# Dealing the preparation steps of the next 512 tokens anew over the 32 slots of a piece

### What does this kernel compute?

```python
h = _layernorm(x, axis=-1) * (1 + ca) + sa                 # x: 4 x 1024 x 256
zxbcdt = hidden_states @ W_in                              # z 4096, x 4096, B 128, C 128, dt 64
xbc = _causal_conv1d(xbc, conv_w, conv_b)                  # 4 taps, then silu
dt = jax.nn.softplus(dt + dt_bias)
y = _ssd(x, dt, A, Bm, Cm, CHUNK)                          # chunks of 128 tokens, 64 heads
y = y + D[None, None, :, None] * x
yg = y * _silu(z)
rms = jax.lax.rsqrt(jnp.mean(ygr * ygr, axis=-1, keepdims=True) + EPS)
x = x + ga * ((ygr * rms) * norm_w) @ W_out
```

### What does the change do?

The preparation steps are bound to other slots on all four engines, and their order in the step lists follows. VectorE gets a fourth place for steps in each group (`slot(n + 3)`). The normalisation `xh` becomes four steps of one chunk each, as does `normed` of the piece before. The transposition of B (`bt`) goes last. ScalarE's silu of B and C and the logarithm stand behind the fourth z tile's silu instead of between the third and the fourth. The load of `x_ln` is issued half a piece earlier, and some stores move.

```diff
-PE_STEPS = ["ht0", "ht1", "dt", "b", "c", "gram", "bt", "cs", "last", "ct", "pt0", "pt1"]
+PE_STEPS = ["ht0", "ht1", "dt", "b", "c", "gram", "cs", "last", "pt0", "pt1", "ct", "bt"]
...
-                    if u == 0 and sc + 1 < NSUP:
-                        load_xln(sc + 1)
+                    if u == 12 and sc + 2 < NSUP:
+                        load_xln(sc + 2)
...
-                now = {8: "ht0", 9: "ht1", 10: "dt", 12: "b", 13: "c", 16: "gram", 17: "bt", 20: "cs", 21: "last", 22: "ct",
-                       24: "pt0", 25: "pt1"}
+                now = {8: "ht0", 9: "ht1", 10: "dt", 12: "b", 13: "c", 17: "gram", 18: "cs", 20: "last", 21: "pt0", 22: "pt1",
+                       24: "ct", 25: "bt"}
...
-                now = {9: ["hh0"], 10: ["hh1"], 12: ["ex", "rawb", "tb"], 13: ["rawc", "tc"], 17: ["bt"], 22: ["ecs", "decays"]}
+                now = {9: ["hh0"], 10: ["hh1"], 12: ["ex", "rawb", "tb"], 13: ["rawc", "tc"], 21: ["decays"], 24: ["ecs"], 25: ["bt"]}
...
                 silu_z(k, 3)
+                silu_bc(k - 1)
                 tap(k + 1, 0)
...
                 silu_z(k + 1, 1)
                 silu_z(k + 1, 2)
-                silu_bc(k)
                 wz_high(k + 2)
...
-                now = {2: ("st0", "st3"), 4: ("ag0", "ve"), 6: ("xh", "xh"), 8: ("h0", "h0"), 9: ("h1", "h1"), 10: ("raw", "edge"),
-                       12: ("u", "den"), 13: ("b0", "b2"), 14: ("c0", "c2"), 16: ("gram", "rec"), 18: ("dt", "floor"),
-                       20: ("cs", "r"), 21: ("lg0", "mid"), 22: ("pa1", "pa2"), 24: ("t0", "dtdec"), 25: ("t1", "t1")}
+                now = {0: ("st0", "st1"), 1: ("st2", "st3"), 2: ("ag0", "ve"), 5: ("xh0", "xh1"), 6: ("xh2", "xh3"),
+                       8: ("h0", "h0"), 9: ("h1", "h1"), 10: ("raw", "abs"), 11: ("edge", "edge"), 12: ("u", "zz"),
+                       13: ("b0", "b2"), 14: ("den", "rec"), 15: ("c0", "c2"), 17: ("gram", "floor"), 18: ("cs", "pa0"),
+                       19: ("r", "pa2"), 20: ("lg0", "lg1"), 21: ("t0", "t0"), 22: ("t1", "dtdec")}
...
-                if u == 8 and sc > 0:
-                    normed(sc - 1)
+                if u in (8, 9, 11, 14) and sc > 0:
+                    normed(sc - 1, (8, 9, 11, 14).index(u))
...
                 scaled_out(n + 3)
+                slot(n + 3)
                 conv(k + 1, 3, 1)
...
-                if u == 9 and sc > 0:
+                if u == 18 and sc > 0:
                     residual(sc - 1)
-                now = {9: ["hl0"], 10: ["hl1"], 17: ["l0", "l1", "l2"]}
+                now = {9: ["hl0"], 10: ["hl1"], 16: ["l0", "l1", "l2"]}
```

More of the change, by code:

```diff
@@ L46 @@
 DA_FLOOR = -87.4
-PE_STEPS = ["ht0", "ht1", "dt", "b", "c", "gram", "bt", "cs", "last", "ct", "pt0", "pt1"]
[L50 to L53, removed]
+PE_STEPS = ["ht0", "ht1", "dt", "b", "c", "gram", "cs", "last", "pt0", "pt1", "ct", "bt"]
+DVE_STEPS = ["st0", "st1", "st2", "st3", "ag0", "ag1", "ag2", "ag3", "ve", "xh0", "xh1", "xh2", "xh3", "h0", "h1", "raw", "abs",
+             "edge", "u", "zz", "b0", "b1", "b2", "den", "rec", "c0", "c1", "c2", "gram", "dt", "da", "floor", "cs", "hi", "pa0",
+             "r", "mid", "pa1", "pa2", "lg0", "lg1", "t0", "t1", "dtdec"]
+ACT_STEPS = ["hh0", "hh1", "ex", "rawb", "tb", "rawc", "tc", "sb", "sc", "ln", "decays", "ecs", "bt"]
 POOL_STEPS = ["rstd", "hl0", "hl1", "l0", "l1", "l2"]
@@ L357, in _ @@
             load_wx(1)
-            store_ecs(0)
             store_parts(0)
@@ L361, in _ @@
             load_rows(0)
+            store_ecs(0)
+            load_xln(1)
             load_rows(1)
@@ L384, in _ @@
                         load_wz(k + 2)
-                    if u == 0 and sc + 1 < NSUP:
-                        load_xln(sc + 1)
+                    if u == 12 and sc + 2 < NSUP:
+                        load_xln(sc + 2)
                     if u == 1 and sc >= 1:
                         load_res(sc - 1)
-                    if u == 12 and sc >= 1:
+                    if u == 20 and sc >= 1:
                         store_mid(sc - 1)
                     if u == 24 and sc + 1 < NSUP:
+                        store_parts(sc + 1)
+                    if u == 26 and sc + 1 < NSUP:
                         store_ecs(sc + 1)
-                    if u == 26 and sc + 1 < NSUP:
-                        store_parts(sc + 1)
             load_res(NSUP - 1)
@@ L489, in free_s @@
                 if n < 0:
-                    pe.wait_ge(*dve_pro(0, "t1"))
+                    pe.wait_ge(*act_pro(0, "bt"))
                 elif not is_last_chunk(n):
@@ L499, in taken @@
                 use = {8: (dve_pro, "h0"), 9: (dve_pro, "h1"), 10: (dve_pro, "raw"), 12: (act_pro, "rawb"), 13: (act_pro, "rawc"),
-                       16: (dve_pro, "gram"), 17: (act_pro, "bt"), 20: (dve_pro, "cs"), 21: (dve_pro, "lg1"), 22: (act_pro, "ecs"),
-                       24: (dve_pro, "t0"), 25: (dve_pro, "t1")}
+                       17: (dve_pro, "gram"), 18: (dve_pro, "cs"), 20: (dve_pro, "lg1"), 21: (dve_pro, "t0"), 22: (dve_pro, "t1"),
+                       24: (act_pro, "ecs"), 25: (act_pro, "bt")}
                 if u == 5 and sc > 0:
@@ L624, in h_turn @@
                 def h_turn(k):
-                    pe.wait_ge(*dve_pro(sc, "xh"))
+                    pe.wait_ge(*dve_pro(sc, "xh3"))
                     for c in range(CH):
@@ L696, in _ @@
             before = {"ht1": (dve_pro, "h0"), "dt": (dve_pro, "h1"), "b": (dve_pro, "raw"), "c": (act_pro, "rawb"),
-                      "gram": (act_pro, "rawc"), "bt": (dve_pro, "gram"), "cs": (act_pro, "bt"), "last": (dve_pro, "cs"),
-                      "ct": (dve_pro, "lg1"), "pt0": (act_pro, "ecs"), "pt1": (dve_pro, "t0")}
+                      "gram": (act_pro, "rawc"), "cs": (dve_pro, "gram"), "last": (dve_pro, "cs"), "pt0": (dve_pro, "lg1"),
+                      "pt1": (dve_pro, "t0"), "ct": (dve_pro, "t1"), "bt": (act_pro, "ecs")}
             for name in PE_STEPS:
@@ L1095, in pro @@
                     step(v.tensor_scalar(veps[:, :], mv[:, :, 1], EPS, None, ALU.add))
-                elif name == "xh":
+                elif name in ("xh0", "xh1", "xh2", "xh3"):
+                    c = int(name[2])
                     v.wait_ge(*pool_pro(sc, "rstd"))
-                    for c in range(CH):
-                        ins = v.tensor_scalar(x_ln[:, c, :], x_ln[:, c, :], mv[:, c, 0:1], rstd[:, c:c + 1], ALU.subtract, ALU.mult)
-                    step(ins)
+                    step(v.tensor_scalar(x_ln[:, c, :], x_ln[:, c, :], mv[:, c, 0:1], rstd[:, c:c + 1], ALU.subtract, ALU.mult))
                 elif name in ("h0", "h1"):
@@ L1200, in gate_rows @@
                     v.wait_ge(gate_chain, n)
-            pro_at(0, "st0", "xh")
+            pro_at(0, "st0", "xh3")
             v.wait_ge(ld_const, N_CONST)
@@ L1216, in _ @@
             v.wait_ge(mod_done, 1)
-            pro_at(0, "h0", "t1")
+            pro_at(0, "h0", "dtdec")
             def turned(n):
@@ L1334, in mean_square, with normed @@
                 v.tensor_scalar(ssq[:, :], bs[:, 0:CH], 1.0 / DI, EPS, ALU.mult, ALU.add).then_inc(d_ssq, 1)
-            def normed(sc):
+            def normed(sc, c):
                 v.wait_ge(p_rms, sc + 1)
                 v.wait_ge(a_acc, 2 * (sc + 1))
[L1339 to L1342, removed]
+                v.scalar_tensor_tensor(out=x_mid[:, c, :], in0=x_mid[:, c, :], scalar=rms[:, c:c + 1],
+                                       in1=ga_row[:, sc // 2, :], op0=ALU.mult, op1=ALU.mult).then_inc(d_mid, 1)
             for k in range(-3, NIT + 1):
@@ L1389, in _ @@
             mean_square(NSUP - 1)
-            normed(NSUP - 1)
+            for c in range(CH):
+                normed(NSUP - 1, c)
             v.wait_ge(p_mid, NSUP)
@@ L1731, in residual @@
             def residual(sc):
-                pool.wait_ge(d_mid, sc + 1)
+                pool.wait_ge(d_mid, CH * (sc + 1))
                 pool.wait_ge(ld_res, 16 * (sc + 1))
```

### What did one profiled run look like?

One profiled execution on the slowest core, in us unless ns is written; L12 is line 12 of the kernel. 1 busy time (PEld: TensorE's weight loads), 2 busy tenths in 40 slices (PEclk: granted clock), 3 DMA queues, 4 the chain that ended last, 5 costly groups with the idle time before them and its releaser, 6 DMA issues.

```text
span 3561.6 us, 61489 instructions
## 1 busy us (share of the span) xinstructions
PE 3215.8 (90%) x21120; PEld 2593.2 (73%) x21120; DVE 2555.3 (72%) x5449; ACT 1789.9 (50%) x3075; POOL 1622.7 (46%) x1564
## 2 busy tenths in 40 slices
PE   5888998998999899899989989999679999999999
PEld 3666676676676676667667666767479899989999
DVE  5778777887877877787877778777555555555554
ACT  2555555565565556556555655656443333333333
POOL 1455544455545445545544544554563232323333
PEclk7999999999999999999999999999889999999999
DMA  2222322222222222223222222222400000000000
GB/s 71 87 68 73 89 66 76 74 76 70 65 85 76 64 77 79 61 68 87 72 69 72 78 61 69 84 76 76 152 1 13 8 13 8 14 8 13 8 13 7
DMA packets 204376, 207.02 MB, mean 58 GB/s; under 512 B 21760, under 2 KB 160704, under 8 KB 203296
## 3 DMA queue, kind: packets, MB, share of 16 engines
q1 hardware_dynamic: 204064, 202.95, 19.3%
HBM read 187.69 MB, written 15.20 MB: 57 GB/s over the span
## 4 chain that ended last, share of the span: by engine, by line
PE 55%; DVE 26%; issue 9%; ACT 4%; POOL 3%; DMA 1%; SPq 0%; DVEq 0%; ACTq 0%; POOLq 0%
PE bank L609 8%; PE bank L771 6%; PE bank L772 6%; PE bank L773 6%; PE bank L450 5%; DVE x_t L1309 5%; PE bank L452 4%; PE bank L451 4%; PE bank L572 4%; PE bank L553 4%; PE bank L523 2%; DVE mix L1250 2%; DVE x_t L1289 2%; PE bank L592 2%; DVE dtx L1228 2%
## 5 line engine op out<-in xcount | busy, mean ns | idle before, releaser
L1309 DVE SCALAR_TENSOR_TENSOR x_t<-bank,cw,x_t 128x511 f32<-128x511 f32 (+2 forms) x768 | 572.2, 745 | 95.2 <-ACT x_t L896 85.0
L1779 POOL TENSOR_TENSOR hid_lo<-hid,hid_hi 128x256 fp32r<-128x256 f32 x384 | 284.7, 741 | 643.8 <-ACT hid_hi L1032 643.8
L1672 POOL TENSOR_TENSOR z_t<-z_t,x_t 128x512 f32<-128x512 f32 x256 | 333.6, 1303 | 462.4 <-DVE x_t L1289 462.4
L912 ACT ACTIVATE bank<-bank 128x512 f32<-128x512 f32 x512 | 282.3, 581 | 456.3 <-PE bank L537 455.0
L609 PE MATMUL bank<-wout,z_t 128*128 128x256 f32 x2048 | 500.3, 388 | 2.6 <-POOL z_t L1672 2.6
L771 PE MATMUL bank<-h_hi,wgu_hi 128*128 128x256 f32 x1536 | 443.0, 288 | 10.4 <-issue 10.4
L1042 ACT ACTIVATE hid<-bank 128x256 f32<-128x256 f32 x384 | 147.1, 383 | 595.3 <-PE bank L773 595.1
L772 PE MATMUL bank<-h_lo,wgu_hi 128*128 128x256 f32 x1536 | 436.9, 284 | 0.0
L609 PEld LDWEIGHTS bank<-wout,z_t 128*128 128x128 f32 x2048 | 385.0, 193 | 70.5 <-issue 11.0
L773 PE MATMUL bank<-h_hi,wgu_lo 128*128 128x256 f32 x1536 | 435.5, 283 | 0.0
L1530 DVE TENSOR_TENSOR hid<-hid,bank 128x256 f32<-128x256 f32 x384 | 161.6, 421 | 351.5 <-PE bank L773 300.0
(11 more groups left out here) (214 smaller groups left out, 7699.9 us busy)
## 6 DMA issues: line engine op xcount, KB each, us to landing
grow<-exp_cs SPq DMA_DIRECT2D x448, 128.0 KB, 3.7
wx_raw<-in_w_in SPq DMA_DIRECT2D x64, 512.0 KB, 4.2
wz_raw<-in_w_in SPq DMA_DIRECT2D x64, 512.0 KB, 4.0
wout<-w_out_norm SPq DMA_DIRECT2D x56, 512.0 KB, 3.4
wgu_raw<-in_wgu SPq DMA_DIRECT2D x4, 1536.0 KB, 14.0
x_ln<-in_x SPq DMA_DIRECT2D x8, 512.0 KB, 4.7
wout<-in_w_out SPq DMA_DIRECT2D x8, 512.0 KB, 4.0
rows_m<-cs_parts SPq DMA_DIRECT2D x256, 6.0 KB
```

What stands on the lines that cost most here:

```text
L1309: v.scalar_tensor_tensor(out=at[:, shift:SUP], in0=bp[:, 0:SUP - shift], scalar=cw[:, GT * g + i, HALO - shift:HALO - shift + 1], in1=at[: ...
L1672: pool.tensor_tensor(z_t[:, k % 2, :, at], z_t[:, k % 2, :, at], x_t[:, k % 2, :, at], ALU.mult).then_inc(p_gate, 1)
L1779: pool.tensor_tensor(hid_lo[:, m % HIDS, :], hid[:, m % 3, :], hid_hi[:, m % HIDS, :].bitcast(F32), ALU.subtract).then_inc(ff_lo, 1)
```

### How fast was the old version?

| what | before |
|---|---|
| time, median of 3 (lowest to highest) | 3555.38 us (3550.29 to 3567.24) |
| profiled execution: its time / its span | 3563.45 us / 3561.6 us |
| TensorE (PE) busy | 3215.8 us, 90% |
| VectorE (DVE) busy | 2555.3 us, 72% |
| ScalarE (ACT) busy | 1789.9 us, 50% |
| GpSimd (POOL) busy | 1622.7 us, 46% |
| chain that ended last, by engine | PE 55%, DVE 26%, issue 9%, ACT 4%, POOL 3% |

### What did the forecast say?

TensorE and VectorE were taken to set the pace in turn in the Mamba stage. Fewer waits, 1.5 us a piece, about 10 us in all, gave 3555 - 10 = 3545 us, range 3490 to 3590 us.

### Faster or slower?

Change in run time: +0.55%.

The kernel became slower: 3579.27 us (median of 8 runs, 3576.63 to 3579.85) against 3559.72 us (8 runs, 3550.29 to 3567.24); the ratio is 1.0055, 95% interval 1.0042 to 1.0067, about 20 us. The 3555.38 us of the kernel before given at the start were the median of the first three of its 8 runs.

The account below looks back on a forecast made before the run.

Parts of the forecast that it names:

- the side that had been given a chance of 0.24: Whole kernel: slower by over 0.5%, chance 0.24; faster by over 0.5% had 0.41, within 0.5% had 0.35.
- Reading the path: Mamba stage: TensorE and VectorE alternate in setting the pace; preparation adds about 35 us a piece, 247 us over seven.
- A better dealing gives a little back, 1.5 us a piece, from fewer waits: Each piece's preparation: silu no longer behind the logarithm, steps farther from what they wait for; about 10 us in all.
- The change removes hardly any work: VectorE's preparation steps: work is moved between groups, emptying groups 5 and 6 and filling group 3, with hardly any removed.
- group 3 grows from 6 to 11 us of steps while groups 1, 4 and 5 shrink by as much: VectorE's steps in a piece: group 3 goes from some 6 to some 11 us, groups 1, 4 and 5 shrink equally.
- Where a step's time passes one to one, moving it changes nothing: Chain of waits in a piece: where step time passes fully into the chain, shifting it between groups gains 0 us.
- Seven microseconds ahead of the first z tile hold bank bp: Group 3, strongest slower case: TensorE waits 3 us more a piece than it gains elsewhere, ending at 3576 us.

### Why was the prediction wrong?

**The outcome and its cause.** The change made the kernel 20 us slower (3579.27 against 3559.72 us, ratio 1.0055), where 10 us faster was forecast. The time lies inside the forecast range of 3490 to 3590 us, on the side that had been given a chance of 0.24. Each part was added alone to the kernel before. The first half of VectorE's new dealing (layer norm, normalisation and dt's first steps in slots 0 to 11, with GpSimd's residual addition moved from slot 9 to slot 18) took 18 us more (ratio 1.0056, interval 1.0035 to 1.0078), moving ScalarE's silu of B and C and the logarithm 11 us more (1.0030, 1.0020 to 1.0039), and the second half of the dealing (slots 12 to 22) nothing (1.0004, 0.9993 to 1.0016). So, counted on the kernel before, the main cause is the first half; it also costs some 13 us when the second half is already there (1.0041 with both halves). The second cause is ScalarE's move. The parts don't add up, 29 us alone against 20 us together, and they depend on each other: in the changed kernel, moving only the denominator and the reciprocal from slot 14 to slot 16 gave 16 of the 20 us back (1.0011, 0.9998 to 1.0023), although the first half and ScalarE's move stayed in. So the 20 us belong to the combination, and what a part costs depends on the others. The first half as the largest part is shown by these runs; which of its steps costs the time is not.

**Reading the path: right.** The prediction said that TensorE and VectorE take turns, that a piece costs some 35 us more than eight groups without steps, and that rearranging can at best close the gaps of TensorE. The group without steps that was read stayed at 34.0 us, and in the mean of pieces 1 to 6 all but 0.5 us of the differences lie in groups 0 to 6.

**"A better dealing gives a little back, 1.5 us a piece, from fewer waits": the step that failed.** It rested on the fourth z tile's silu no longer standing behind the logarithm and on steps standing farther from what they wait for. TensorE's wait for that silu, 1.64 us, did go. But ScalarE's silu of B and C, table load and logarithm now stand ahead of the next x tile's tap, which starts 3.25 us after that silu instead of 0.49 us, and TensorE waits 3.46 us in one piece for what hangs on the tap, where it had waited 1.64 and 1.17 us. Behind this wait its products ran at the lower clock, 2.04 us for eight that had taken 1.13 us. This is so in every second piece; in the others a wait of 1.82 us became one of 2.35 us and the clock held. The move alone cost 11 us. The prediction saw the wait in front of the moved work and not the engine's next instruction behind it.

**"The change removes hardly any work", and group 3 grows from 6 to 11 us of steps while groups 1, 4 and 5 shrink by as much: mis-sized.** The count took the steps' lengths as fixed. In piece 3 VectorE's steps fell from 32.5 to 29.3 us in all. Those of slots 14 to 17, which the prediction counts as group 3, grew from 5.5 to 8.0 us, and those of slots 6 to 9 and 18 to 25 fell by 6.7 us together. In the first half alone they grew instead: the normalisation in four steps took 27.2 us over the kernel instead of 18.4 us, 1.3 us more a piece, and in the profiled executions a piece grew by the same 1.3 us. That the one comes from the other is not shown by a run.

**"Where a step's time passes one to one, moving it changes nothing": wrong.** VectorE's work of a piece fell from 247.7 to 244.8 us and the piece grew by 1.9 us. Groups 2, 5 and 6 lost 6.2 us of VectorE work together and shrank by 4.6 us; groups 0, 1, 3 and 4 gained 3.3 us of it and grew by 7.1 us. The price of a microsecond depends on its place.

**"Seven microseconds ahead of the first z tile hold bank bp", the way to the slower side: borne out in the changed kernel, and not as a price of that place.** It gave 3576 us, near the measured time. The steps there took 5.7 us, and the wait of 2.70 us is there in each of pieces 1 to 6, with a granted clock of 0.50 to 0.64 over the 4.8 us behind it. Taking denominator and reciprocal away from it in the changed kernel gave 16 us back, 2.3 us a piece; the z tile still waited 1.8 to 2.3 us, but the wait of 1.3 to 1.8 us for the scaled output just ahead was gone. Yet the same denominator and reciprocal put there in the kernel before made it 9 us faster (0.9976, 0.9964 to 0.9987), although TensorE's wait there grew to 3.3 to 3.8 us, and the whole second half with the very wait of 2.70 us cost nothing. So what this place costs depends on what else is in the neighbouring slots, and that 3576 us came so near is in part chance.

**The parts that the prediction left out.** The prediction counted only VectorE's and ScalarE's steps. GpSimd's residual addition (2.39 us), moved from slot 9 to slot 18, stood in the diff, and the engine was only 46% busy; in the rows it delays ScalarE's tap of group 5 by way of the gate product, and VectorE waits 0.84 us longer there.

**What stays open.** The profiled executions of the kernel before and of the one with the first half are 9 us apart (3563.45 and 3572.52 us) and not 18 us, as the medians are: the kernel before varies by 17 us from run to run. Of these 9 us, pieces 1 to 6 hold 8 us (groups 0, 1 and 5 grew by 0.6, 0.9 and 1.0 us a piece, groups 3 and 4 by 0.7 us together, group 2 gave 1.5 us back and the last group 0.5 us) and the last piece 4 us (255.8 against 251.6 us from its first copy of z weights to its last group's); what follows the last copy gave 3 us back. What the median has beyond that is in no trace. Which of the first half's steps costs most, the residual addition, the normalisation in four parts or the layer norm, was not separated. Why the denominator and the reciprocal in slot 14 cost 16 us in the changed kernel and gain 9 us in the kernel before is not explained. Nor is why ScalarE's order is worth 5 to 7 us with the new dealing and nothing once denominator and reciprocal stand in slot 16.

### What carries over to other kernels?

When work is moved in in-order engines, look at the instruction right behind its new place and at who hangs on that one, on every engine that the diff touches, also the half-idle ones; the wait that the move takes away is only half of the account. Judge a move by the length of the whole period: here a new wait of 2.70 us was paid back by other groups in one kernel, while in another three groups that grew by 1 us or less, without a striking wait, were the larger loss. Read more than one period: here every second piece had the longer wait and the low clock. Before a bundle of moves is kept, time it in halves, on the old kernel and on the new one, as the parts don't add up.

### What did the runs show of the hardware?

In piece 3 two waits of TensorE of 1.64 and 1.17 us with 3 us between their ends left the granted clock at 1.00; one of 3.46 us at the same place was followed by 4.8 us at a granted clock of 0.50, with products of 512 columns starting 0.43 us apart instead of 0.23 us. One of 2.35 us in the next piece was not. The wait of 3.46 us was also the most idle time in all, so whether its amount or its being in one piece counts is not separated. Nor does the mean clock tell the time: of two kernels with the same mean granted clock in their profiled executions, 0.972, one took 3579 us and the other 3566 us.

VectorE's small steps took different times beside GpSimd's work and without it. A cast of 256 columns into `parts` took 1.02 us in the kernel before and 0.29 us in the changed one, and the subtraction `cs_r` 1.38 against 0.42 us. VectorE before (piece 4), then GpSimd at that time, then VectorE after (piece 3; in piece 3 of the kernel before the two took 1.02 and 1.37 us):

```profile
1549.22 1.02 DVE L1160 CAST parts<-cs_hi 128x256 f32<-128x256 bf16 x1
1550.28 1.38 DVE L1162 TENSOR_TENSOR cs_r<-cs,cs_hi 128x256 f32<-128x256 f32 x1
```

```profile
1549.00 1.09 POOL L1660 TENSOR_TENSOR state<-state,decays 128x512 f32<-128x512 f32 x1
1550.05 1.32 POOL L1672 TENSOR_TENSOR z_t<-z_t,x_t 128x512 f32<-128x512 f32 x1
```

```profile
1238.96 0.29 DVE L1160 CAST parts<-cs_hi 128x256 f32<-128x256 bf16 x1
...
1240.74 0.42 DVE L1162 TENSOR_TENSOR cs_r<-cs,cs_hi 128x256 f32<-128x256 f32 x1
```

The long cast ended at 1550.24 us, 0.15 us after GpSimd's state product had ended at 1550.09 us, and the subtraction at 1551.66 us, 0.29 us after the gate product; in the changed kernel GpSimd was idle at those times, from 1238.36 us on. The Trainium skill ("SBUF — State Buffer", section "SBUF: two separate sides") says that VectorE in some modes, or with two SBUF inputs, and GpSimd lock a shared port pair for a whole instruction, whichever starts first; these rows agree. Over the whole kernel the six steps that split the cumulative sums took 21 us less and C's taps 7.5 us less, while the normalisation of x took 8.8 us more; that is most of VectorE's 22 us less work. It bought no time.
